# Own values weighed during the feed-forward products, own-term matmuls ahead of the lower triangle

## The edit

ScalarE's work behind the scores is put in another order: the upper half of `low_table` and the weighing of half 0 first, then the four gate copies, the copy of the first feed-forward product, the weighing of half 1, the copy of the second feed-forward product. `own_ready` counts once per half. TensorE issues `attend_own(0)` between the two feed-forward products and `attend_own(1)` behind the second, ahead of `solve_low(0)`.

```diff
@@ TensorE
             mm.then_inc(ffn_first, 1)
-            pe.wait_ge(ffn_first_kept, 1)
-            for m in range(KD):
-                for k in range(KD):
-                    mm = pe.matmul(ps[:, V_BANK, m * D:(m + 1) * D], first[:, k, m * P:(m + 1) * P], mem.ffn_a2[:, k, :],
-                                   start=(k == 0), stop=(k == KD - 1))
-            mm.then_inc(ffn_summed, 1)
...
             def attend_own(s):
                 if s == 0:
                     pe.wait_ge(g_kept, HC // 2)
-                    pe.wait_ge(own_ready, 1)
+                pe.wait_ge(own_ready, s + 1)
...
+            attend_own(0)
+            pe.wait_ge(ffn_first_kept, 1)
+            for m in range(KD):
+                for k in range(KD):
+                    mm = pe.matmul(ps[:, V_BANK, m * D:(m + 1) * D], first[:, k, m * P:(m + 1) * P], mem.ffn_a2[:, k, :],
+                                   start=(k == 0), stop=(k == KD - 1))
+            mm.then_inc(ffn_summed, 1)
+            attend_own(1)
             solve_low(0)
-            attend_own(0)
             attend(0)
             solve_low(1)
-            attend_own(1)
             turn(0)
             attend(1)
@@ ScalarE
-            act.wait_ge(ffn_first, 1)
-            act.wait_ge(turned_back, 2)
-            act.activation(first.rearrange("p a b -> p (a b)"), ps[:, V_BANK, :], ACT.Copy).then_inc(ffn_first_kept, 1)
+            act.wait_ge(kq_ready, HC)
+            act.activation(low_table[:, :, :, HALF:L].rearrange("p s h t -> p (s h) t"),
+                           cst["unit"][:, HALF:L].unsqueeze(1).broadcast_to([P, SUBS * HEADS, L - HALF]),
+                           ACT.Copy).then_inc(low_ready, 1)
+
+            def weigh_own(s):
+                for h in range(HEADS):
+                    at = s * HEADS + h
+                    a = act.activation(weighed[:, s, h * DH:(h + 1) * DH], v_rows[:, s, h * DH:(h + 1) * DH], ACT.Copy,
+                                       scale=OWN_OF_TOKEN[:, at:at + 1])
+                a.then_inc(own_ready, 1)
+
+            act.wait_ge(own_turned, 1)
+            weigh_own(0)
             for k, c in enumerate(GATE_ORDER):
                 act.wait_ge(g_summed, k + 1)
                 act.activation(gate[:, 2 * c:2 * c + 2].rearrange("p a b -> p (a b)"), ps[:, c, :],
                                ACT.Copy).then_inc(g_kept, 1)
+            act.wait_ge(ffn_first, 1)
+            act.wait_ge(turned_back, 2)
+            act.activation(first.rearrange("p a b -> p (a b)"), ps[:, V_BANK, :], ACT.Copy).then_inc(ffn_first_kept, 1)
+            weigh_own(1)
             act.wait_ge(ffn_summed, 1)
             act.activation(mem.ffn_whole.rearrange("p a b -> p (a b)"), ps[:, V_BANK, :],
                            ACT.Copy).then_inc(loads.whole, 1)
-            act.wait_ge(kq_ready, HC)
-            act.activation(low_table[:, :, :, HALF:L]...).then_inc(low_ready, 1)
-            act.wait_ge(own_turned, 1)
-            for s in range(SUBS):
-                for h in range(HEADS):
-                    ...
-            a.then_inc(own_ready, 1)
```

More of the change, by code:

```diff
@@ L689, in _ @@
                            ACT.Copy).then_inc(loads.whole, 1)
-            act.wait_ge(kq_ready, HC)
-            act.activation(low_table[:, :, :, HALF:L].rearrange("p s h t -> p (s h) t"),
-                           cst["unit"][:, HALF:L].unsqueeze(1).broadcast_to([P, SUBS * HEADS, L - HALF]),
-                           ACT.Copy).then_inc(low_ready, 1)
-            act.wait_ge(own_turned, 1)
-            for s in range(SUBS):
-                for h in range(HEADS):
-                    at = s * HEADS + h
-                    a = act.activation(weighed[:, s, h * DH:(h + 1) * DH], v_rows[:, s, h * DH:(h + 1) * DH], ACT.Copy,
-                                       scale=OWN_OF_TOKEN[:, at:at + 1])
-            a.then_inc(own_ready, 1)
             def keep_low(s):
```

## The computation

```python
def step(S, inp):                       # one token t, per head
    qt, kt, vt, at, bt = inp
    ot = einsum('bhd,bhde->bhe', qt, S)
    ot = ot + D_param * sum(qt * kt, -1) * vt          # the own term
    kS = einsum('bhd,bhde->bhe', kt, S)
    S_new = at * (S - bt * kt[..., None] * kS[..., None, :]) + bt * kt[..., None] * vt[..., None, :]
    return S_new, ot
...
on = o * rsqrt(mean(o * o, -1) + EPS) * onorm_w
return (g * silu(on)).reshape(Bb, Tt, H * DH) @ Wo
```

```python
h = h @ weight; h = h @ aux_weight1; h = h @ aux_weight2   # last layer
```

## The kernel as it stood

| | |
|---|---|
| median of 3 runs | 303.35 us (301.02 to 305.61) |
| profiled execution, its own time | 305.03 us |
| its span, slowest core (core 6) | 303.2 us |
| spans of the 8 cores | 297.8 to 303.2 us |
| granted TensorE clock of the cores | 0.897 to 0.926 |
| busy, share of the span | PE 82%, DVE 63%, ACT 51%, POOL 25% |

### Its profile

How to read it: one execution, slowest core, us unless ns; L and a number is a source line. 1 busy time by engine, 2 the same in 40 slices (tenths; PEclk the granted TensorE clock), 3 DMA queues, 4 the chain that set the end, 5 groups by cost and what they waited for, 6 DMA issues and landing times.

```text
span 303.2 us, 5961 instructions; the slowest of 8 cores (297.8 to 303.2 us)
## 1 busy us (share of the span) xinstructions
PE 249.2 (82%) x2414; PEld 202.7 (67%) x2414; DVE 192.4 (63%) x386; ACT 155.5 (51%) x355; POOL 75.2 (25%) x93
## 2 busy tenths in 40 slices
PE   8888867845895499689999999994969989977883
PEld 5757656745684178688999999983968535644252
DVE  0024899996999334314536125569994897999931
ACT  1124976643309637635272217459850665949603
POOL 0010586000000000024323032034751324455500
PEclk9999999955599789799999999999695799999795
DMA  7999999100000000009800000044000005300000
GB/s 173 343 305 339 300 321 306 61 0 4 2 1 2 0 4 2 2 11 224 317 6 1 2 2 1 4 113 164 2 0 0 0 0 132 150 1 0 19 0 17
DMA packets 6891, 25.27 MB, mean 83 GB/s; under 512 B 896, under 2 KB 1856, under 8 KB 5968
## 3 DMA queue, kind: packets, MB, share of 16 engines
q1 hardware_dynamic: 6864, 24.90, 26.6%
HBM read 24.60 MB, written 0.29 MB: 82 GB/s over the span
## 4 chain that ended last, share of the span: by engine, by line
PE 25%; DVE 10%; issue 8%; POOL 5%; DMA 4%; ACT 2%; POOLq 0%; ACTq 0%; DVEq 0%; SPq 0%
PE ps_layers L1113 7%; PE ps_layers L1101 6%; POOL scratch L1567 5%; DVE scratch L1527 3%; DVE scratch L1462 3%; DMA w_up_early<-b_c 2%; DMA b_c<-scratch 2%; PE ps_layers L1087 2%; PE ps_layers L1333 2%; PE ps_layers L1071 1%; PE ps_layers L1347 1%; PE ps_layers L118 1%; PE ps_layers L135 1%; PE ps_layers L1313 1%; DVE ps_layers L1502 1%
## 5 line engine op out<-in xcount | busy, mean ns | idle before, releaser
L1442 ACT ACTIVATE scratch<-scratch 128x124 f32<-128x124 f32 x128 | 38.1, 388 | 6.0 <-DVE scratch L1527 3.5
L1527 DVE TENSOR_TENSOR_SCAN scratch<-scratch,ps_layers 128x512 f32<-128x512 f32 x32 | 38.6, 1211 | 0.0
L1333 PE MATMUL ps_layers<-scratch,const 128*128 128x512 f32 x64 | 33.9, 657 | 2.0 <-POOL scratch L1567 2.0
L755 DVE SCALAR_TENSOR_TENSOR scratch<-scratch,vec 128x256 f32<-128x256 f32 x72 | 30.2, 482 | 5.7 <-ACT scratch L589 4.4
L1220 POOL TENSOR_TENSOR scratch<-scratch 128x512 f32<-128x512 f32 x16 | 20.6, 1308 | 47.5 <-DVE scratch L1194 44.0
L1567 POOL TENSOR_TENSOR scratch<-scratch,w_up_early 128x512 f32<-128x512 f32 x16 | 18.5, 1157 | 30.4 <-DVE scratch L1527 19.8
L413 PE MATMUL ps_layers<-scratch 128*128 128x256 f32 x96 | 22.1, 382 | 3.0 <-DMA scratch<-in_Wkqv 1.5
L1113 PE MATMUL ps_layers<-scratch 128*128 128x128 f32 x128 | 18.2, 302 | 7.3 <-DVE scratch L1203 7.3
L1333 PEld LDWEIGHTS ps_layers<-scratch,const 128*128 128x128 f32 x64 | 11.7, 203 | 16.6 <-POOL scratch L1567 8.2
L1113 PEld LDWEIGHTS ps_layers<-scratch 128*128 128x128 f32 x128 | 17.1, 215 | 7.7 <-DVE scratch L1203 7.7
L413 PEld LDWEIGHTS ps_layers<-scratch 128*128 128x128 f32 x96 | 17.7, 190 | 5.9 <-DMA scratch<-in_Wkqv 1.9
(11 more groups left out here) (205 smaller groups left out, 503.7 us busy)
## 6 DMA issues: line engine op xcount, KB each, us to landing
scratch<-in_Wkqv SPq DMA_DIRECT2D x1, 3072.0 KB, 18.6
scratch<-in_x_and_W SPq DMA_DIRECT2D x4, 512.0 KB, 7.4
w_up_early<-in_W_up SPq DMA_DIRECT2D x4, 512.0 KB, 20.5
w_down_early<-in_W_down SPq DMA_DIRECT2D x4, 512.0 KB, 22.2
scratch<-in_W_up SPq DMA_DIRECT2D x4, 512.0 KB, 10.0
scratch<-in_W_down SPq DMA_DIRECT2D x4, 512.0 KB, 11.8
scratch<-in_Wg SPq DMA_DIRECT2D x1, 1024.0 KB, 20.5
scratch<-in_Wo SPq DMA_DIRECT2D x1, 1024.0 KB, 24.4
```

Of the source, the lines that this page charges most:

```text
L755: dve.scalar_tensor_tensor(own, padded[n % 2][:, kind * SEQ:(kind + 1) * SEQ, j:j + L], tap_weight(kind, n, j), own, ALU.mult, ALU.add).th ...
L1333: pe.matmul(self.ps[:, self.SUMS, :], self.mem.cst["ident"], self.weighed[(i * STATES + n) % Y_BUFFERS].rearrange("p a b -> p (a b)"), sta ...
L1442: a = act.activation(out[:, c, :, 1:L], self.delta[i].rearrange("p c (q l) -> p c q l", l=L)[:, c, :, 1:L], ACT.Exp, scale=self.neg_a[:, w ...
L1527: dve.tensor_tensor_scan(state, self.factor[s % FACTORS].rearrange("p a b -> p (a b)"), self.input_bank(s), 0.0, ALU.mult, ALU.add).then_i ...
```

## A guess before measuring

A chain across three engines bounds the kernel, with ScalarE's late weighing holding up attend(0). Gains of 5.3 and about 1 us, less perhaps 1, make 5 to 6 (core 0 about 4); 5.2 taken: 298.2 us, range 295.4 to 301.2.

## On the chip

Change in run time: -0.94%.

| | before | after |
|---|---|---|
| median of 20 runs each | 305.16 us | 300.78 us |
| profiled execution, its own time | 305.03 us | 301.39 us |
| its span, slowest core (core 6) | 303.2 us | 299.6 us |
| mean of the 8 spans of the profiled execution | 299.6 us | 295.9 us |
| granted TensorE clock of the cores | 0.897 to 0.926 | 0.884 to 0.921 |

The kernel became faster by 0.9%: the ratio of the times is 0.9906, 95% interval 0.9881 to 0.9931, or 2.9 us (2.1 to 3.6) of 305.16. The forecast gain was 5.2 us.

What follows compares the result with a forecast made beforehand.

Steps and rivals of the forecast that it cites:

- ScalarE stands idle for 9.17 us and can weigh then: ScalarE ahead of the first feed-forward copies: half the weighing (3.9 us) moves into idle time, half behind the first product's copy.
- `attend(0)` will start with the table, the square 6.2 us earlier on the core shown: TensorE's `attend(0)` starts at 101.1 in place of 106.4, gaining 5.3 us; ScalarE squares at 103.3 rather than 109.52.
- The second own pair was to delay the lower triangle (`solve_low(0)`) by 1.3 us: On TensorE, `attend_own(1)` ends near 97.6, pushing `solve_low(0)` back 1.3 us; its copy ends about 100.6, ahead of the table.
- The pair takes 3.75 us because the clock is low after the wait: TensorE's first own-term pair took 3.75 us against 1.99; with a shorter wait `attend(0)` gains about 1 us more.
- On a core at the full clock only the order gains, about 4 us: Core 0, same stretch at a granted clock of 1.00: only the order gains, about 4 us.
- Behind the square TensorE idles some 2.5 us and may give back 1 us at the low clock: TensorE before turning the normed values: idles some 2.5 us, which may give 1 us back at the low clock.
- The gain carries to the end: Everything behind the changed stretch follows from the residual sum, so the gain, taken as 5.2 us, should carry through.
- The feared way to a slower kernel, new waits that drop the clock: Several later stretches: four clock drops at 1.8 us each outweigh the gain, about 305 us; over 2% slower, chance 0.03.

## Looking back

### Why the prediction was right about the mechanism and too high in the gain

The main cause of the outcome is the order on ScalarE. "Own term" is the product that TensorE adds from values that ScalarE has weighed in 32 small products; "the square" is ScalarE's first use of the attention's sum, behind the product with DVE's table (`attend(0)`). Times "from the scores" are counted from DVE's first transpose of the scores, which starts at slightly different times in each execution. Before, the weighing ended 24.5 to 26.1 us from the scores; the table ended at 24.5, so on seven of eight cores the weighing came last (on the eighth both ended together), and TensorE's pair of own matmuls, 1.96 or 3.75 us, came on top. With ScalarE's new order alone and TensorE's as before, the square started 3.9 us earlier in the mean of the cores, of the 4.3 us that the whole change brings there. The spans of single cores with a granted clock of 0.88 or more were 3.8 us shorter on one chip and 4.2 on another (299.54 to 295.33 us), as short as with the whole change (295.6 us).

- ScalarE stands idle for 9.17 us and can weigh then. Right: the first 16 products ran at 86.18 to 90.11 in what had been idle time, the others directly behind the copy of the first feed-forward product.
- `attend(0)` will start with the table, the square 6.2 us earlier on the core shown. Right: 6.3 us on core 6 (33.0 to 26.7 us from the scores). The second own pair was to delay the lower triangle (`solve_low(0)`) by 1.3 us; it did by 0.1 us on core 6 and by up to 1.2 on core 5, without harm, since the table is later still.
- The pair takes 3.75 us because the clock is low after the wait. Right on the core shown. With TensorE's waits filled and nothing else changed, the pair took 1.96 us on all eight cores and the square came 1.4 us earlier. On core 4 of the kernel before the clock fell in the wait ahead of the lower triangle and was still low at the pair, which had waited only 1.13 us.
- On a core at the full clock only the order gains, about 4 us. This is the step that failed. Core 0 gained 1.9 us (28.9 to 27.0), and the three cores with the pair at the full clock 2.5 us in the mean, while the five with the pair at the low clock gained 5.4, as forecast for the core shown (5 to 6). The granted clock of the stretch had been read on core 0, but not the two instants that set the gain: there the weighing ended at 102.27, 0.3 us behind the table's 102.0, so that hardly more than the pair itself, 1.96 us, could go. On core 6 it ended 1.5 us behind the table and the pair took 3.75. Core 6, from which the other terms came, had the largest gain of all eight. So the mean at the square was 4.3 us where 5.2 had been taken. How many cores are of either kind changes from one execution to the next: in a second trace of each kernel five of six cores had the slow pair before, and the mean gain was 5.3 us.
- Behind the square TensorE idles some 2.5 us and may give back 1 us at the low clock. Not so on core 6: it paused for 1.32 and 1.01 us ahead of turning the normed values, and its clock was 1.00 there.
- The gain carries to the end. In the pair of traces 4.3 us at the second residual sum became 3.6 us in the mean of the spans (299.6 to 295.9). The 0.7 us lie about 100 us later, where a core is in one of two groups about 2.7 us apart, with a longer or a shorter stretch at the low clock: four of eight cores were in the long group after and two before. Over all traces it was 9 of 22 cores with ScalarE's new order and 7 of 22 with the old one, so that the change moves cores into it is not shown.
- The feared way to a slower kernel, new waits that drop the clock, came in part. On cores 1 and 3 of the changed kernel the clock fell to 0.50 in `attend(0)`, behind waits of 1.96 and 2.75 us for the table, and the square came 0.7 and 0.5 us later than on five others; on core 6 the matmuls between 92 and 107 us ran at the full-clock lengths (1.88 to 1.99 us for a pair). Against gains of 5.6 and 5.2 us on those two cores that is little.

By cores the gain of the whole change is thus 3.6 us (299.6 to 295.9 in the pair of traces, 299.2 to 295.6 over all executions on another chip), and the ratio of the times of the slowest core gives 2.9 us, interval 2.1 to 3.6. The two measures differ: one is a mean over cores, the other goes by the slowest of eight. For the kernel before, the spans of single cores are on record for only one of the 20 executions behind that ratio, so what makes the slowest core gain less stays open.

The Trainium skill, "ScalarE: Activation LUTs", section "What ACT_TABLE_LOAD costs", gives for an ACTIVATE with one per-partition operand about 280 ns + 0.833 ns per element, and 93 ns of overlap between neighbours; for 64 elements this is an estimate of 333 ns each and 240 ns from start to start. The trace agrees. The group of the weighing products before, in the list of groups (line, engine, operation, shapes, count | busy us, mean ns | idle before):

```profile
L698 ACT ACTIVATE scratch<-scratch 128x64 f32<-128x64 f32 x32 | 7.7, 335 | 0.0
```

335 ns each, and 7.73 / 32 = 242 ns from start to start. The change moves this time and does not shorten it: the two halves take 3.93 and 3.91 us on core 6.

### What to carry to other kernels

When work on one engine is moved into its idle time, the gain is the distance between the end of what was late and the end of the next thing that is waited for, here the table: read both instants, on every core, and add what stands behind the late one. The slowest core of one profile can have the largest gain of all; a sum made from it alone is then too high. And the order on the engine that consumes is worth little once its input is early: here 0.4 of 4.3 us.

### What the runs showed of the hardware

- The same wait lowers TensorE's clock on some cores and not on others. In the changed kernel `attend(0)` started after a wait of 2.75 us on core 3 and on core 7. On core 3 the clock fell to 0.50 about a microsecond later and 256 records took 5.42 us; on core 7 it stayed at 1.00 and 188 records took 2.89 us.
- A low clock can outlast the product behind the wait that brought it. On core 4 of the kernel before, the lower triangle came after a pause of 4.16 us and took 3.64 us for 128 records that take 1.99 at the full clock; the own pair came after only 1.13 us more and still took 3.75. On core 0 the triangle took 3.27 us after a pause of 3.82, and after 1.84 us more the clock was back and the pair took 1.96. On core 6 the triangle was at the full clock (1.99 us after 2.59) and the pair at the low one (3.75 us after 4.35).
- Taking work away can make what follows later. Without the own term four of eight cores ran `attend(0)` partly at the low clock, and the square came at 27.4 us from the scores in the mean against 26.9 with it. All eight cores had two waits there (2.99 and 1.89 us on core 0) with only the lower triangle between them.
